# Node stage of a graph block: one normalisation instead of two, weights folded, the key-value sum held in PSUM, the zero fill issued later

### What does this kernel compute?

```python
def _layernorm(x, axis=-1, eps=1e-05):
    m = jnp.mean(x, axis=axis, keepdims=True); v = jnp.var(x, axis=axis, keepdims=True)
    return (x - m) / jnp.sqrt(v + eps)
# x: 3125 nodes x 256, 53125 edges
xn = _layernorm(x)
# graph branch, _L0_gnn_ref(xn, ...): a second layer norm, on the normalised rows, with ln_g and ln_b
x_norm = _layernorm(xn) * ln_g + ln_b
q, k, v = x_norm @ Wq.T + bq, x_norm @ Wk.T + bk, x_norm @ Wv.T + bv   # tables the edges gather from
...
# linear attention branch, _L0_mix_ref(xn, ...)
Q, K, v = elu(xn @ Wq) + 1, elu(xn @ Wk) + 1, (xn @ Wv) / L    # 8 heads of 32
KV = einsum('nshd,nshv->nhdv', K, v); Z = 1 / (einsum(Q, K.sum(axis=1)) + ATT_EPS)
...
x = x + gnn(xn) + mix(xn)          # each branch adds xn itself once more: x + 2 xn + ...
x = x + _L0_ffn_ref(_layernorm(x))  # routed experts
```

### What was edited?

There is one normalisation for each tile, kept with an added column of ones for all tiles; the second normalisation is a factor for each row, `scale2 = 1/sqrt(var/(var + eps) + eps)`, applied as VectorE evicts q, k and v of the graph branch. `ln_g` is multiplied into the rows of the weights once, and `ln_b` goes through the weights into the bias once. So there is one transpose for a tile, and no v of the attention branch: TensorE sums `kpos` against `[xn, 1]` (257 columns) into two PSUM banks over all tiles, and at the end the sum is transposed and multiplied by the v weights. The statistics come in three groups of tiles (0 to 3, 4 to 12, 13 to 25), the second and third within the loop, at tiles 0 and 2. The zero fill is issued once the tiles of the second group are normalised, still ahead of the stores of rows on the same queue; GpSimd makes the zeros. The loops of the stage are unrolled. Removed lines longer than three are left out of the diff, as they stand in the kernel above.

```diff
...
-    turn_bank, q_banks, kv_banks, mix_banks, sums_bank = banks[0], banks[1:3], banks[3:5], banks[5:7], banks[7]
+    side_banks, q_banks, kv_banks, sum_banks = banks[0:2], banks[2:4], banks[4:6], banks[6:8]
+    GROUPS_X = ((0, 4), (4, 13), (13, NT))
...
+        xn = b("xn", [P, NT, D + 1])
...
-        kpos, vext = b("kpos", [P, 2, D]), b("vext", [P, 2, KB, P + 1])
+        kpos = b("kpos", [P, 2, D])
...
+        outer, outer_t = b("outer", [P, KB, D + 1]), b("outer_t", [P, KB, D])
...
+        windows = Windows(nc, s, b, v, sum_banks[0])
...
         @block.sync
         def _(sp):
+            xr = v["x"].rearrange("(t p) c -> p t c", p=P)
+            for g, (lo, hi) in enumerate(GROUPS_X):
+                sp.dma_start(x_all[:, lo:hi, :], xr[:, lo:hi, :]).then_inc(x_in[g], 16)
+                if g == 0:
+                    sp.dma_start(w_raw[:, :, :], v["w_gnn"].rearrange("(k p) c -> p k c", p=P)).then_inc(w_in, 16)
+                    sp.dma_start(ln_cols[:, :, :], v["ln_cols"]).then_inc(w_in, 16)
+                    sp.dma_start(bias[:, :], v["b_gnn"]).then_inc(w_in, 16)
+                    sp.dma_start(w_mix[:, :, :], v["w_mix"].rearrange("(k p) c -> p k c", p=P)).then_inc(mix_in, 16)
+                    sp.dma_start(bo[:, :], v["bo"]).then_inc(w_in, 16)
+                    sp.dma_start(mask[:, :], v["row_mask"]).then_inc(w_in, 16)
             windows.load(sp)
...
             sp.wait_ge(zeros_made, 1)
+            sp.wait_ge(normed, GROUPS_X[1][1])
             sent = 0
...
+            for c in range(NT):
+                h = c % 2
+                sp.wait_ge(q_ready, c + 1)
+                sp.dma_start(q_table[c * P:(c + 1) * P, :], q[:, h, :]).then_inc(rows_out[h], 16)
...
+            g.memset(zeros[:, :], 0.0).then_inc(zeros_made, 1)
+            g.memset(xn[:, :, D:D + 1], 1.0).then_inc(ones_made, 1)
             g.wait_ge(consts_made, 3)
...
         @block.vector
         def _(d):
-            d.memset(zeros[:, :], 0.0).then_inc(zeros_made, 1)
-            first = Own(d, d_own)
-            first.link(d.memset(v["mix_q"][:, TILES, :], 0.0))
+            own = Own(d, d_own)
+            def statistics(g):
+                lo, hi = GROUPS_X[g]
+                d.wait_ge(x_in[g], 16)
+                for t in range(lo, hi):
+                    d.bn_stats(stats[:, t, :], x_all[:, t, :]).then_inc(stat, 1)
+                for t in range(lo, hi):
+                    d.wait_ge(stat, t + 1)
+                    d.bn_aggr(mv[:, t, :], stats[:, t, :]).then_inc(aggr, 1)
+                d.wait_ge(aggr, hi)
+                d.tensor_scalar(rs[:, lo:hi], mv[:, lo:hi, 1], LN_EPS, None, ALU.add).then_inc(var, 1)
+            def scales(g):
+                lo, hi = GROUPS_X[g]
+                d.wait_ge(std, 2 * g + 1)
+                own.link(d.reciprocal(rs[:, lo:hi], rs[:, lo:hi]))
+                own.link(d.tensor_tensor(scale2[:, lo:hi], mv[:, lo:hi, 1], rs[:, lo:hi], ALU.mult))
+                own.link(d.tensor_tensor(scale2[:, lo:hi], scale2[:, lo:hi], rs[:, lo:hi], ALU.mult))
+                d.tensor_scalar(scale2[:, lo:hi], scale2[:, lo:hi], LN_EPS, None, ALU.add).then_inc(var, 1)
+                for t in range(lo, hi):
+                    d.tensor_scalar(xn[:, t, 0:D], x_all[:, t, :], mv[:, t, 0:1], rs[:, t:t + 1],
+                                    ALU.subtract, ALU.mult).then_inc(normed, 1)
+                d.wait_ge(std, 2 * g + 2)
+                d.reciprocal(scale2[:, lo:hi], scale2[:, lo:hi]).then_inc(scaled, 1)
+            def residual(c):
+                d.wait_ge(normed, c + 1)
+                own.link(d.scalar_tensor_tensor(out=x_all[:, c, :], in0=xn[:, c, 0:D], scalar=2.0, in1=x_all[:, c, :],
+                                                op0=ALU.mult, op1=ALU.add))
+                d.tensor_tensor(x_all[:, c, :], x_all[:, c, :], bo[:, :], ALU.add).then_inc(idle, 1)
+            def positive(c):
+                h = c % 2
+                d.wait_ge(exp_ready, c + 1)
+                d.scalar_tensor_tensor(out=v["mix_q"][:, c, :], in0=q_banks[h][:, D:2 * D], scalar=0.0,
+                                       in1=qneg[:, h, :], op0=ALU.max, op1=ALU.add).then_inc(idle, 1)
+                if c >= 2:
+                    d.wait_ge(sums_done, c - 1)
+                last = d.scalar_tensor_tensor(out=kpos[:, h, :], in0=side_banks[h][:, D:2 * D], scalar=0.0, in1=kneg[:, h, :],
+                                              op0=ALU.max, op1=ALU.add)
+                if (c + 1) * P > NODES:
+                    own.link(last)
+                    last = d.tensor_scalar(kpos[:, h, :], kpos[:, h, :], mask[:, c:c + 1], None, ALU.mult)
+                last.then_inc(k_ready, 1)
+            def evict(c):
+                h = c % 2
+                d.wait_ge(q_done, c + 1)
+                if c >= 2:
+                    d.wait_ge(rows_out[h], 48 * (c // 2))
+                d.scalar_tensor_tensor(out=q[:, h, :], in0=q_banks[h][:, 0:D], scalar=scale2[:, c:c + 1], in1=bias[:, 0:D],
+                                       op0=ALU.mult, op1=ALU.add).then_inc(q_ready, 1)
+                d.wait_ge(kv_done, c + 1)
+                d.scalar_tensor_tensor(out=kv[:, h, :], in0=kv_banks[h][:, :], scalar=scale2[:, c:c + 1], in1=bias[:, D:3 * D],
+                                       op0=ALU.mult, op1=ALU.add).then_inc(kv_ready, 1)
+            d.memset(v["mix_q"][:, NT:TILES + 1, :], 0.0).then_inc(idle, 1)
+            statistics(0)
+            d.wait_ge(w_in, 80)
+            d.wait_ge(consts_made, 3)
+            for k in range(KB):
+                d.tensor_scalar(b_cols[:, k, :], ones[:, :], ln_cols[:, 1, k:k + 1], None, ALU.mult).then_inc(w_ready, 1)
+            for k in range(KB):
+                d.tensor_scalar(w_gnn[:, k, :], w_raw[:, k, :], ln_cols[:, 0, k:k + 1], None, ALU.mult).then_inc(w_ready, 1)
+            scales(0)
+            d.wait_ge(b_done, 1)
+            own.link(d.tensor_tensor(bias[:, 0:2 * D], bias[:, 0:2 * D], sum_banks[0][:, :], ALU.add))
+            own.link(d.tensor_tensor(bias[:, 2 * D:3 * D], bias[:, 2 * D:3 * D], sum_banks[1][:, 0:D], ALU.add))
+            d.sem_inc(b_ready, 1)
             windows.vector(d)
...
+            d.sem_inc(b_ready, 1)
+            d.wait_ge(scaled, 1)
+            for c in range(NT):
+                if c in (0, 2):
+                    statistics(1 + c // 2)
+                residual(c)
+                if c:
+                    positive(c - 1)
+                evict(c)
+                if c in (0, 2):
+                    scales(1 + c // 2)
+                    d.wait_ge(scaled, 2 + c // 2)
+            positive(NT - 1)
 
         @block.scalar
         def _(a):
-            def turned_rows(r, c):
-
+            def roots(g):
+                lo, hi = GROUPS_X[g]
+                for part, root in enumerate((rs, scale2)):
+                    a.wait_ge(var, 2 * g + part + 1)
+                    a.activation(root[:, lo:hi], root[:, lo:hi], ACT.Sqrt).then_inc(std, 1)
+            def turned_rows(c):
+                a.wait_ge(turned, c + 1)
+                a.activation(rows_all[:, c, :], side_banks[c % 2][:, 0:D], ACT.Copy).then_inc(copied, 1)
+            own = Own(a, a_own)
+            roots(0)
+            turned_rows(0)
+            for c in range(NT):
                 h = c % 2
...
+                a.wait_ge(q_ready, c + 1)
+                a.activation(qneg[:, h, :], q_banks[h][:, D:2 * D], ACT.Relu, scale=-1.0).then_inc(a_own, 1)
+                if c + 1 < NT:
+                    turned_rows(c + 1)
+                a.wait_ge(mix_done, c + 1)
+                a.activation(kneg[:, h, :], side_banks[h][:, D:2 * D], ACT.Relu, scale=-1.0).then_inc(a_own, 1)
+                a.wait_ge(a_own, 2 * c + 2)
+                a.activation(qneg[:, h, :], qneg[:, h, :], ACT.Exp, scale=-1.0).then_inc(idle, 1)
+                a.activation(kneg[:, h, :], kneg[:, h, :], ACT.Exp, scale=-1.0).then_inc(exp_ready, 1)
+                if c in (0, 2):
+                    roots(1 + c // 2)
+            a.wait_ge(sums_done, NT)
+            for k in range(KB):
+                a.activation(outer[:, k, :], sum_banks[k][:, 0:D + 1], ACT.Copy).then_inc(outer_ready, 1)
+            a.wait_ge(outer_ready, KB)
+            for k in range(KB):
+                a.activation(kv_sum[:, k, P:P + 1], outer[:, k, D:D + 1], ACT.Copy).then_inc(idle, 1)
+            a.wait_ge(outer_turned, 1)
+            a.activation(outer_t[:, :, :].rearrange("p k c -> p (k c)"), side_banks[0][:, :], ACT.Copy).then_inc(outer_copied, 1)
+            a.wait_ge(product_done, 1)
+            a.activation(kv_sum[:, :, 0:P], side_banks[1][:, 0:D].rearrange("p (k c) -> p k c", k=KB), ACT.Copy,
+                         scale=1.0 / NODES).then_inc(idle, 1)
 
         @block.tensor
         def _(t):
-            def turn(r, c):
+            def turn(c):
+                t.wait_ge(normed, c + 1)
+                if c >= 2:
+                    t.wait_ge(k_ready, c - 1)
```

(230 more changed lines are left out.)

### What does the profiler show before the change?

The page is one execution under the profiler, slowest core; times in us unless marked ns, Lnnn a source line. Parts: engine busy times, 40 slices in busy tenths (PEclk is TensorE's granted clock), DMA queues, the critical chain, the costliest instruction groups (busy, mean ns, idle before and its releaser), DMA issues. The chain is left out here.

```text
span 1524.6 us, 28979 instructions
## 1 busy us (share of the span) xinstructions
PE 1348.6 (88%) x6318; PEld 929.5 (61%) x6318; DVE 1069.9 (70%) x3555; ACT 622.7 (41%) x1370; POOL 689.5 (45%) x707
## 2 busy tenths in 40 slices
PE   0899958999999999999999999999949608999995
PEld 0566635676666766666666676676737505556653
DVE  8777726888888888888888888888836602434543
ACT  0344433555555455555545555555523202221220
POOL 0233343666665666666566666656600060211221
PEclk9999977999999999999999999999979858999998
DMA  9522265777777777777777777778733441453331
GB/s 350 171 102 95 95 165 183 209 215 215 213 210 225 208 205 220 213 216 209 224 205 205 228 210 209 218 216 217 197 98 90 126 165 32 109 146 86 91 92 17
DMA packets 151777, 263.08 MB, mean 173 GB/s; under 512 B 32425, under 2 KB 105975, under 8 KB 151754
## 3 DMA queue, kind: packets, MB, share of 16 engines
q0 software_dynamic: 55840, 134.30, 33.8%
q1 hardware_dynamic: 95914, 128.53, 26.8%
HBM read 213.01 MB, written 51.44 MB: 173 GB/s over the span
## 5 line engine op out<-in xcount | busy, mean ns | idle before, releaser
L679 POOL DMA_INDIRECT f_kv<-kv_table,f_idx x424 | 445.2, 1050 | 262.9 <-DVE f_msg L860 135.1
L727 PE MATMUL bank<-f_w,f_attr 65*128 65x512 f32 x840 | 385.1, 601 | 20.7 <-DMA f_weight<-in_weight 14.7
L727 PEld LDWEIGHTS bank<-f_w,f_attr 65*128 65x128 f32 x840 | 157.3, 192 | 178.4 <-issue 159.3
L770 ACT ACTIVATE f_dkv<-bank 128x512 f32<-128x512 f32 x420 | 227.3, 596 | 37.5 <-PE bank L727 35.6
L758 PE MATMUL bank<-f_msg,f_give 128*128 128x256 f32 x832 | 201.9, 384 | 0.0
L812 DVE TENSOR_TENSOR f_prod<-bank,f_kv 128x512 f32<-128x512 f32 x210 | 139.1, 684 | 54.2 <-DMA f_kv<-kv_table,f_idx 35.0
L860 DVE TENSOR_TENSOR f_msg<-f_kv,f_dkv 128x256 f32<-128x256 f32 x416 | 173.1, 416 | 0.0
L739 PEld LDWEIGHTS bank<-f_window,f_pick 128*128 128x128 bf16 x1260 | 124.1, 99 | 74.5 <-issue 61.2
L758 PEld LDWEIGHTS bank<-f_msg,f_give 128*128 128x128 f32 x832 | 149.8, 190 | 28.4 <-DVE f_msg L860 10.8
L739 PE MATMUL bank<-f_window,f_pick 128*128 128x256 bf16 x1260 | 157.1, 275 | 0.0
L818 DVE CUSTOM_DVE_ANT_0 f_prod<-f_prod,f_dkv 128x256 f32<-128x256 f32 x420 | 153.7, 420 | 0.0
(11 more groups left out here) (198 smaller groups left out, 1930.7 us busy)
## 6 DMA issues: line engine op xcount, KB each, us to landing
f_row<-in_dst_row SPq DMA_DIRECT2D x54, 512.0 KB
f_window<-parts_table SPq DMA_DIRECT2D x106, 192.0 KB, 6.3
x_w<-in_e_w SPq DMA_DIRECT2D x16, 1024.0 KB, 7.8
f_attr<-in_attr SPq DMA_DIRECT2D x54, 260.0 KB
acc<-f_total POOLq DMA_DIRECT2D x106, 128.0 KB
f_kv<-kv_table,f_idx POOLq DMA_INDIRECT x424, 4.0
kv_table<-n_kv SPq DMA_DIRECT2D x26, 256.0 KB, 2.0
r_part<-acc SPq DMA_DIRECT2D x52, 128.0 KB, 2.1
```

The source lines that it names most:

```text
L679: g.indirect_dma_start(kv[:, slot, :], None, kv_table, bass.IndirectOffsetOnAxis(ap=idx[:, (quad // 2) % 2, slot:slot + 1], axis=0))\
L727: nc.tensor.matmul(banks[PROJ_BANKS[n % 4]][:, :], attr[:, (n // HALF) % 2, at:at + P], w[:, :], start=True, stop=True).then_inc(proj_done, 1)
L770: a.activation(dkv[:, n % SLOTS, :], banks[PROJ_BANKS[n % 4]][:, :], ACT.Silu).then_inc(silu_done, 1)
```

### How fast was the old version?

| | |
|---|---|
| time, median of 3 (lowest to highest) | 1524.63 us (1524.27 to 1525.95) |
| the profiled execution's span | 1524.6 us |
| busy in it: TensorE, VectorE, ScalarE, GpSimd | 1348.6, 1069.9, 622.7, 689.5 us |
| node stage: first transpose on TensorE | 43.5 us |
| node stage: period of a tile in the steady loop | 6.08 us |
| node stage: last VectorE operation ends, next stage's first load | 207.8 us, 209.0 us |
| from 60 to 175 us: TensorE busy / VectorE busy | 115.0 of 115.0 / 86.6 us |
| granted TensorE clock from 0 to 200 us | 1.00 of full |

### Did it help?

The edit cost 0.71% of the run time.

The changed kernel takes 1536.13 us (1534.35 to 1536.89, four runs) against 1524.59 (1524.27 to 1525.95): a ratio of 1.0071, 95% interval 1.0057 to 1.0086. It is 0.7% slower, which is little but clear of the spread of the runs. The forecast was 1528 us, in a range from 1513 to 1535, so the time lies just above the range.

The account below looks back on a forecast made before the run. The prediction took TensorE to bound the loop in the first 208 us. Tile 2 held to 72, tile 4's products at 86, 22 tiles to 205 and a 7 us tail gave 212 against 207.8: 1528 us, 1513 to 1535.

Parts of the forecast that it names:

- The chain: First tiles: the fill starts near 39 us, tile 0's stores wait behind it, tile 2's eviction waits for them until about 72.
- the third group's roots and norms: After tile 2's eviction: 10 us, then the positive part that frees tile 4's transpose; tile 4's products start near 86 us.
- what the shorter loop gains: Over 26 tiles of the loop: some 17 us from the shorter tile period, most of it given back at the zero fill.
- the length of the block: Zero fill on the store queue: its 13 transfers take 33 us, from 39 to about 72, as they occupied the queue before.
- tile 4's products: Loop at tile 4: they start near 86 us, after which 22 tiles at 5.4 us reach 205.
- Tiles in the steady loop: Each tile on TensorE: 6.08 - 0.94 - 0.38 + 0.61, so about 5.4 us.
- The tail behind the last full tile: End of the stage: last sums, transposes, product and four PSUM copies, all in a chain, take about 7 us.
- if tile 2 were evicted near 50 us: Strongest other side: first tiles' stores do not wait for the whole fill, kernel about 1506 us; faster overall had chance 0.30.

### Why the direction was right and the size wrong

**The main cause.** The change makes the kernel 11.5 us slower (1536.13 against 1524.59) because it issues the 13 transfers of the zero fill when the tile loop has begun, as one block on the queue that stores each tile's rows, ahead of tile 0's stores. The buffers hold two tiles, so VectorE can't evict tile 2 (copy its products out of PSUM) until tile 0 is stored; it waited 28.9 us, and ScalarE and TensorE behind it. With one transfer sent behind the stores of each of the first 13 tiles the kernel took 1507.14 us, 29 us less than the changed kernel. With the fill issued at the start again it took 1512.83. With the late fill as the only change to the kernel before, that one took 1543.51 against 1526.22. These three runs put the loss on the fill's place from both sides. With the fill left at the start, the rest of the change makes the kernel 0.9% faster (ratio 0.9907, 0.9890 to 0.9924); with the zeros spread as well it is 1.3% (0.987, 0.9853 to 0.9887).

**Queue or bandwidth.** The same late block issued by GpSimd on its own queue, behind tile 1's stores, filled the DMA engines as much (332 to 338 GB/s from 50 to 70 us), and the kernel took only 1512.69 us. There tile 2's last store landed at 67.1 us while the block's last transfer landed at 90.6; in the changed kernel tile 0's last store landed at 77.2, behind the last zeros at 76.0. The order within one queue is thus the larger part. The Trainium skill, "DMA: Bandwidth & Descriptors", section "Queues, rings and completion order", says that each DMA engine consumes a ring's descriptors in order and takes turns between the queues that have work. The traces agree in these landings. A store beside the full block still landed later, 7.7 us after issue in the median, against 1.9 for the stores of parts in the steady loop.

**The chain was right.** The forecast said that tile 2 would be held by tile 0's stores behind the fill, that the fill would begin near 39 us (it began at 38.95), that the third group's roots and norms would then hold tile 4, and that the delay would use up what the shorter loop gains, so that the kernel would be some 4 us slower.

**The term that failed: the length of the block.** The forecast took 33 us from the fill's start to tile 0's rows in HBM, and so tile 2's eviction at 72. It measured 38.3 us (38.95 to 77.26). The 33 us were the time in which SyncE was busy issuing in the kernel before, 10.84 to 43.96. That kernel's last zeros landed at 53.0, 9 us later, while its first two tiles ran; the first operation that needs a landed store there is tile 2's eviction, at 61.45, and it did not wait. Issue is not landing: in the changed kernel, too, tile 0's rows landed 10 us behind the fill's 28.6 us of issue (its transfers landed 11.1 us after issue in the median). In the kernel before with the late fill the same length was 37.2 us, so 33 would have been short there too.

The same gap as a rate: in the 38.3 us the DMA engines moved 324 GB/s in the mean, 12.4 MB of zeros and stores. From 10 to 40 us the kernel before moved 377 to 386 GB/s; at 380 those 12.4 MB would take about 33 us, an estimate. Where the late fill was in the kernel before, the mean was 335 GB/s. Why the rate is lower is open. It is not the new code alone: the changed kernel with the fill at its start moved 385 GB/s from 20 to 30 us.

The miss put tile 2's eviction 5.3 us later than forecast and tile 4's products 5.8 us later, at 91.8 instead of 86. That is most of the 8 us between forecast and result; from there to the stage's end it took 126.4 us where the forecast had 126, and what is left is rounding in the forecast and the spread of runs.

**Steps that measured as forecast.** Tiles in the steady loop follow each other in 5.42 us (5.4 forecast) instead of 6.08. The tail behind the last full tile (last sums, transposes, product and copies) took 6.4 us, from 211.9 to 218.3 (7 forecast). The forecast also gave what the kernel would take if tile 2 were evicted near 50 us, 1506; with the zeros spread it was evicted at 48.23 and the kernel took 1507.14. The profiled difference, 10.4 us, is the stage's alone: -27.8 us for the earlier first products, +48.2 in tiles 0 to 3, -10.0 behind them. The medians differ by 11.5 us; the 1.1 us between is within the spread of the runs (2.5 us for the changed kernel).

**What is still in the stage.** Even with the zeros spread, tiles 0 to 3 take 44 us (first products at 18.8 us, tile 4's at 62.9), where four tiles need 22 by the steady period. There VectorE does the second and third group's statistics and norms ahead of evictions, and the reductions for the edge windows, and waits 7.0 us for ScalarE's roots. What this is worth was not tried.

### What carries over to other kernels?

A bulk transfer whose only user is far away still has a place in a queue, and what stands behind it there can be a double buffer's store: ask what each transfer delays, not only when it is needed itself. Where the transfer must share the queue, send it in pieces behind the stores of each step; here this cost nothing that shows at 271 GB/s and a DMA share of 0.78. In a forecast, take the length of a block from its first issue to the landing of what stands behind it, and not from the time that the issuing engine was busy: 38.3 us against 28.6 here. The rate may differ too (324 GB/s here, 377 to 386 in the kernel before), so put a range on it.

### What did the runs show of the hardware?

SyncE's issue of the 13 fill transfers took 28.6 us in one block, up to 4.1 us each, but 0.44 us each in the median where they were sent one per tile. Its issue thus ran on with the landing, about 11 us ahead of it; that a full queue holds it back is an inference from these times. The same block took GpSimd 11.8 us to issue (7.08 + 4.74), and the last of it landed 34.7 us after its issue. GpSimd was free again while its zeros were still landing.

The granted TensorE clock was 0.50 from 60 to 76 us, where TensorE did nothing. When the work came back the eight passes of 128 columns took 2.08 us instead of 1.05 at tile 3, and 1.87 at tile 4, ahead of which TensorE had waited again. At tile 1, behind 4.75 us of waiting, they had taken 2.07. Tile 5's products start 6.23 us behind tile 4's, where the steady loop has 5.42, so the lower clock costs some 0.8 us there. The Trainium skill, "TensorE: Matmul & The Clock Gate", Part 1, names 1.2 and 2.4 GHz as the two levels; the factor of two agrees. In the kernel before the first eight passes took 1.92 us as well, although its profile has the granted clock at 1.00 from 0 to 200 us. There the clock on the page and the durations do not agree, and no run tells why.
